# A ring of nine weight buffers, smaller rings for the second halves and one scatter count in the expert part of a transformer layer

## The chip, the cores and the metric

The kernel runs on one core of a Trainium2 chip. The core has TensorE (PE; the loading of its weights is listed apart as PEld), VectorE (DVE), ScalarE (ACT), GpSimd (POOL), SyncE (SP) and 16 DMA engines that the queues of SP and of POOL share. Time is device time of one execution in microseconds (us); the figure that counts is the median of several executions. The profile is of one further execution. TensorE's clock has two levels, 1.2 and 2.4 GHz; the profile gives the granted one as a share of the full level.

## The reference

One layer in float32 on 2048 tokens of width 512: a linear attention, then a mixture of experts. What the change touches is the second part:

```
logits = xf @ w_cls.T                         # 64 choices: 32 experts, 32 that do nothing
_, topk_idx = jax.lax.top_k(softmax(logits) + bias, K)        # K = 8
# every expert e takes at most CAP = 256 of its tokens
gu = jnp.einsum('ech,ehf->ecf', buf, w_gate_up)               # 512 -> 2 x 256
g, u = jnp.split(gu, 2, axis=-1)
y = jnp.einsum('eci,eih->ech', silu(g) * u, w_down)           # 256 -> 512
routed_out = jnp.einsum('tk,tkh->th', w_r, y_exp)             # back to the tokens, weighted
out = routed_out * (1.0 + w_z.sum(-1, keepdims=True))
```

Each expert has 1 MB of `w_gate_up` and 0.5 MB of `w_down`, 48 MB for the 32.

## The kernel before, in words

Three blocks follow each other: `attention`, `routing` and `experts`. All engines meet at the end of each.

In float32 each product is made of three matmuls on rounded operands: high by high, high by low, low by high. So every raw weight has to be split: ACT writes the high half into `w_h` (`split_high`, L1069), DVE writes raw minus high into `w_l` (`split_low`, L1076), in three parts for each expert.

`routing` (L631 to L1051) takes 16 chunks of 128 tokens through the output projection, the normalisation and the choice of experts. It writes the normalised tokens with their weights to `xn2d` in device memory, and at its end the lists of tokens: for expert e, column 2e of `si` holds its first 128 tokens and column 2e + 1 the next 128. Raw weights of experts 0 to 2 are loaded in this block (L751, L752).

`experts` runs over e = 0 to 31, each with a first half t = 0 and a second half t = 1 of 128 tokens. With these inputs only experts 0, 1, 11, 18, 25 and 27 have a second half. Every engine reads a flag from `si` and branches round the work of the second half where there is none (`both`). The order on each engine is the order in which the code is written:

- SP loads raw weights into a ring of three: up weights (`wgu`, L1137) and down weights (`wd`, L1139) of expert e wait until DVE has taken the low halves of expert e - 3.
- POOL first issues the gathers of experts 0 to 5, both halves (`gather`, L1155, an indirect DMA from `xn2d` into one of six buffers of `xg`). Then for each e: if there is no second half, a filler copy of 64 bytes (`no_scatter`, L1166) which raises the semaphore of the second scatter; the two gathers of expert e + 6, which wait for act(e); then `scatter` (L1174), an indirect DMA that adds `y` to `out`. Since it reads, adds and writes, the first scatter of expert e waits until all of expert e - 1 has landed. The block ends with POOL's waits for the last ones.
- PE, for each e: the transposes of a for e - 1 (`turn_a`, L1226), the transposes of the gathered tokens of e + 1 (`turn`, L1204, one PSUM bank for each half), the up products of e (`up`, L1217), the down products of e - 1 (`down`, L1238). Ahead of the loop stands turn(0).
- ACT, for each e: `a_high` of e - 1, `x_high` of e + 1 (both L1301), two parts of `w_high` of e + 2, `silu` of e (L1326), the third part, and `weigh` of e - 1 (L1338), which copies PSUM to `y`. y has four buffers for each half, so weigh(e) waits for the scatter of e - 4.
- DVE, for each e: `a_low`, `x_low` of e + 1, two parts of the low split of e + 2, `act` of e (L1269), the third part.

## Time and profile before

| what | us |
|---|---|
| median of three runs (1025.07 to 1026.66) | 1025.31 |
| span of the profiled execution | 1019.6 |
| median less that span | 5.7 |
| PE busy | 909.3 (89%) |
| DVE busy | 766.4 (75%) |
| ACT busy | 503.8 (49%) |
| POOL busy | 494.5 (48%) |
| mean granted clock of TensorE | 0.957 |

The shares are over all three blocks. Attention takes about half of the span, routing ends at 747 us, and the expert block takes the rest, 272 us. It has limits of its own, and must be read from its own rows. The profile's timeline gives each instruction's start and duration with the idle time before it in brackets and who ended it; the list of waits sums these; a view by stretches gives busy time, clock and DMA share in each.

### The profile page before, as it was taken

How to read it: one execution, taken by the hardware profiler on the slowest of the kernel's cores; microseconds unless marked ns; L12 is line 12 of the kernel's file. 1: busy time of each engine (PE TensorE's matmuls, PEld its weight loads, DVE VectorE, ACT ScalarE, POOL GpSimd, SP SyncE). 2: the span in 40 equal slices, each digit the busy share in tenths (PEclk: the TensorE clock that was granted, in tenths of full speed). 3: DMA queues.
4: the chain of work that ended last, by engine and by line, in shares of the span. 5: the costliest groups of instructions: out<-in, count | busy, mean ns of one | idle time of the engine just before them, and what ended most of it. 6: DMA issues, size and time to landing. Idle time of an engine off the chain costs nothing. (4 is left out here: it accounts for less than half of the span.)

```text
span 1019.6 us, 14540 instructions
## 1 busy us (share of the span) xinstructions
PE 909.3 (89%) x4377; PEld 736.6 (72%) x4377; DVE 766.4 (75%) x1821; ACT 503.8 (49%) x867; POOL 494.5 (48%) x420
## 2 busy tenths in 40 slices
PE   4789999999999999999799999999759988697960
PEld 3577888888888888888578888888547666475850
DVE  6977988888888888888877777776577967586730
ACT  5454555555555555554652222222237867575730
POOL 2466766666667666666500000000046456667652
PEclk9999999999999999999999999999859999798995
DMA  8001111111111111112653653431149999898743
GB/s 296 6 32 47 58 37 58 47 58 42 51 54 46 48 48 58 42 48 86 262 193 133 257 194 127 142 136 65 64 149 286 330 287 269 227 276 262 216 64 41
DMA packets 52759, 131.03 MB, mean 129 GB/s; under 512 B 12156, under 2 KB 14588, under 8 KB 46528
## 3 DMA queue, kind: packets, MB, share of 16 engines
q1 hardware_dynamic: 41248, 114.67, 32.1%
q0 software_dynamic: 11424, 15.29, 8.3%
q8 instruction: 43, 0.70, 0.3%
q14 instruction: 44, 0.36, 0.1%
HBM read 106.53 MB, written 35.91 MB: 140 GB/s over the span
## 5 line engine op out<-in xcount | busy, mean ns | idle before, releaser
L595 POOL TENSOR_TENSOR a_t<-a_t 128x512 f32<-128x512 f32 x80 | 105.1, 1314 | 101.8 <-DVE a_t L358 101.8
L1076 DVE TENSOR_TENSOR w_l<-raw,w_h 128x1024 fp32r<-128x1024 f32 x96 | 114.8, 1222 | 13.4 <-ACT w_h L1069 11.7
L604 POOL TENSOR_TENSOR a_fQ<-a_fQ,a_den 128x512 f32<-128x512 f32 x64 | 88.0, 1376 | 71.8 <-DVE a_den L396 71.8
L213 PE MATMUL a_PQ<-w_h,a_xT_h 128*128 128x512 f32 x384 | 106.7, 400 | 10.3 <-DVE w_l L345 9.6
L775 PE MATMUL r_PY<-w_h,r_o_h 128*128 128x512 f32 x256 | 106.5, 416 | 3.4 <-DVE r_o_l L866 3.4
L1046 POOL TENSOR_SCALAR r_vr<-r_mv 128x1 f32<-128x1 f32 x16 | 8.4, 525 | 205.3 <-DVE r_mv L877 205.3
L1174 POOL DMA_INDIRECT out<-m_y,si x38 | 66.0, 1736 | 78.9 <-DMA out<-m_y,si 51.7
L213 PE MATMUL a_PQ<-w_l,a_xT_h 128*128 128x512 f32 x384 | 103.7, 392 | 0.0
L213 PE MATMUL a_PQ<-w_h,a_xT_l 128*128 128x512 f32 x384 | 103.5, 392 | 0.0
L775 PE MATMUL r_PY<-w_h,r_o_l 128*128 128x512 f32 x256 | 101.9, 398 | 0.0
L1069 ACT ACTIVATE w_h<-raw 128x1024 fp32r<-128x1024 f32 x96 | 97.8, 1054 | 8.1 <-DMA m_ident<-in_cr 7.8
L775 PE MATMUL r_PY<-w_l,r_o_h 128*128 128x512 f32 x256 | 101.7, 397 | 0.0
L392 DVE CUSTOM_DVE_ANT_0 a_m<-a_fQ,a_z 128x128 f32<-128x128 f32 x256 | 100.4, 445 | 0.0
L611 POOL TENSOR_TENSOR a_A_l<-a_A,a_A_h 128x512 fp32r<-128x512 f32 x64 | 89.0, 1390 | 6.5 <-ACT a_A_h L480 6.5
L213 PEld LDWEIGHTS a_PQ<-w_h,a_xT_h 128*128 128x128 f32 x384 | 70.2, 190 | 25.5 <-issue 11.4
L357 DVE TENSOR_TENSOR a_t<-a_PQ,a_tab 128x512 f32<-128x512 f32 x80 | 55.0, 688 | 42.0 <-PE a_PQ L213 42.0
L213 PEld LDWEIGHTS a_PQ<-w_l,a_xT_h 128*128 128x128 f32 x384 | 72.7, 189 | 15.7
L213 PEld LDWEIGHTS a_PQ<-w_h,a_xT_l 128*128 128x128 f32 x384 | 72.7, 189 | 15.3
L494 ACT ACTIVATE a_t<-a_t 128x512 f32<-128x512 f32 x80 | 50.0, 626 | 67.6 <-POOL a_t L595 67.6
L1155 POOL DMA_INDIRECT m_xg<-xn2d,si x58 | 71.9, 1239 | 19.9 <-issue 16.8
L480 ACT ACTIVATE a_QT_h<-a_PT 128x512 fp32r<-128x512 f32 x64 | 38.1, 596 | 80.9 <-PE a_PT L221 80.9
L775 PEld LDWEIGHTS r_PY<-w_h,r_o_h 128*128 128x128 f32 x256 | 48.7, 190 | 12.7 <-issue 3.8
(169 smaller groups left out, 2184.7 us busy)
## 6 DMA issues: line engine op xcount, KB each, us to landing
raw<-in_wgu SPq DMA_DIRECT2D x32, 1024.0 KB
oT<-a_o SPq DMA_DIRECT2D x64, 256.0 KB, 2.4
raw<-in_wd SPq DMA_DIRECT2D x32, 512.0 KB
v_l<-oT SPq DMA_DIRECT2D x11, 1024.0 KB, 7.1
v_h<-oT SPq DMA_DIRECT2D x5, 1024.0 KB, 6.5
out<-r_x SPq DMA_DIRECT2D x18, 256.0 KB, 2.0
a_xin<-in_x SPq DMA_DIRECT2D x16, 256.0 KB, 3.0
v_l<-in_wq SPq DMA_DIRECT2D x4, 1024.0 KB, 12.6
```

The lines of the kernel that those rows point to most:

```text
L213: last = eng.matmul(bank[:, :], a[:, k, :], w[:, 4 * i + k, :], start=s == 0 and k == 0, stop=s == 2 and k == 3)
L357: eng.tensor_tensor(heads(t1[:, r % 2, :]), q, spread(tab[:, c % 2, 0, :]), ALU.mult)
L392: last = eng.tensor_tensor_reduce(m[:, cols], fQ[:, n % 3, cols], z[:, c % 2, g * P:(g + 1) * P], 1.0, 1e-6, ALU.mult, ALU.add, den[:, n % ...
L494: eng.activation(t2[:, r % 2, :], t1[:, r % 2, :], ACT.Relu, scale=-1.0).then_inc(sm["r"], 1)
L595: eng.tensor_tensor(t1[:, r % 2, :], t1[:, r % 2, :], t2[:, r % 2, :], ALU.add).then_inc(sm["xr"], 1)
L604: eng.tensor_tensor(q, q, den[:, n % 2, :].unsqueeze(2).broadcast_to([P, 4, P]), ALU.mult).then_inc(sm["fs"], 1)
L611: eng.tensor_tensor(A_l[:, n % 2, :], A[:, n % 2, :], f(A_h[:, n % 2, :]), ALU.subtract).then_inc(sm["Al"], 1)
L775: last = eng.matmul(PY[c % 2][:, :], a[:, c % 2, h * P:(h + 1) * P], b[:, h, :], start=h == 0 and s == 0, stop=h == NH - 1 and s == 2)
L1069: eng.activation(high, src, ACT.Copy).then_inc(sm["m_wh"], 1)
L1076: eng.tensor_tensor(low, src, high.bitcast(F32), ALU.subtract).then_inc(sm["m_wl"], 1)
L1155: eng.indirect_dma_start(xg[:, e % 6, t, :], None, xn2d[:, :], bass.IndirectOffsetOnAxis(ap=ids[:, i:i + 1], axis=0), bounds_check=T - 1, ...
L1174: eng.indirect_dma_start(out[:, :], bass.IndirectOffsetOnAxis(ap=si[:, i:i + 1], axis=0), y[:, e % 4, t, :], None, compute_op=ALU.add).the ...
```

## The change

Seven edits, most of them in `experts`:

1. The ring of raw weights has nine entries instead of three, and each entry holds the raw weights and their low halves; `w_l` is not a separate ring any more. Three entries are in the old `raw`, four in `v_l` with `w_l` (free when the last projection is done), one half in `v_h`, the rest in new tiles. `load_up` and `load_down` (after's L1065 to L1072) issue the loads. For e of 9 and more, the load of the up weights waits for both up products of e - 9, that of the down weights for both down products of e - 9.
2. In routing, SP issues the up weights of expert 7 in chunk 5. After the last chunk it waits for the last projection, issues the loads of experts 3 and 4, then the last store of routing weights, then experts 5 and 6. The rest of 7 and expert 8 follow in the expert block behind the load of `m_ident` and the first expert's gather.
3. The gather buffers are six for first halves (`xg0`) and three for second halves (`xg1`). POOL issues the first gather of e + 6 and the second gather of e + 3 in turn e; second gathers for 0 to 2 stand ahead of the loop.
4. `y` has four buffers for first halves and two for second ones. weigh(e, 1) waits for the scatters of e - 2.
5. One semaphore counts 32 for each expert. The filler copy is gone: a scatter without a second half adds 32 itself. The wait for expert e - 1 and the branch now stand ahead of the first scatter.
6. On PE, for e = 0 only, the up products come ahead of turn(1). ACT's wait for `m_ident` stands behind the first two parts of the high split of expert 1.
7. SP, not POOL, waits for the last scatter.

```diff
@@ routing, SP @@
-                        eng.dma_start(raw[e][:, 0:4, :], wgu[e]).then_inc(sm[f"m_wg{e}"], 16)
-                        eng.dma_start(raw[e][:, 4:6, :], wd[e]).then_inc(sm[f"m_wd{e}"], 16)
+                        load_up(sm, eng, ring, wgu, c - 2)
+                        load_down(sm, eng, ring, wd, c - 2)
+                    if c == 5:
+                        load_up(sm, eng, ring, wgu, 7)
...
+                eng.wait_ge(sm["r_y"], NC)
+                for e in (3, 4):
+                    load_up(sm, eng, ring, wgu, e)
+                    load_down(sm, eng, ring, wd, e)
                 store_w(NC - 1)
+                for e in (5, 6):
+                    load_up(sm, eng, ring, wgu, e)
+                    load_down(sm, eng, ring, wd, e)
@@ experts, SP @@
-                for e in range(3, NE):
-                    eng.wait_ge(sm["m_wl"], 3 * (e - 3) + 2)
-                    eng.dma_start(raw[e % 3][:, 0:4, :], wgu[e]).then_inc(sm[f"m_wg{e % 3}"], 16)
-                    eng.wait_ge(sm["m_wl"], 3 * (e - 3) + 3)
-                    eng.dma_start(raw[e % 3][:, 4:6, :], wd[e]).then_inc(sm[f"m_wd{e % 3}"], 16)
+                load_down(sm, eng, ring, wd, 7)
+                load_up(sm, eng, ring, wgu, 8)
+                load_down(sm, eng, ring, wd, 8)
+                for e in range(RING, NE):
+                    for t in range(2):
+                        eng.wait_ge(sm[f"m_gu{t}"], e - RING + 1)
+                    load_up(sm, eng, ring, wgu, e)
+                    for t in range(2):
+                        eng.wait_ge(sm[f"m_yd{t}"], e - RING + 1)
+                    load_down(sm, eng, ring, wd, e)
+                eng.wait_ge(sm["m_s"], 32 * NE)
@@ experts, POOL @@
+                def gather_second(e):
+
+                    if e >= NE:
+                        return
+                    if e >= 3:
+                        eng.wait_ge(sm["m_a1"], e - 2)
+                    else:
+                        eng.wait_ge(sm["m_xg"], e + 1)
+                    gather(e, 1)
...
                 for e in range(NE):
-                    no_scatter(e)
-                    if e + 6 < NE:
-                        gather(e + 6, 0)
-                        gather(e + 6, 1)
-                    scatter(e, 0)
+                    gather_first(e + 6)
+                    gather_second(e + 3)
+                    load_flag(eng, regs, e)
+                    if e >= 1:
+                        eng.wait_ge(sm["m_s"], 32 * e)
                     with eng.If_lt(regs[e % 7], T):
-                        scatter(e, 1)
-                eng.wait_ge(sm["m_s0"], 16 * NE)
-                for i in range(2):
-                    eng.wait_ge(sm[f"m_s1{i}"], 16 * (NE // 2))
+                        scatter(e, 0, 16)
+                        scatter(e, 1, 16)
+                    with eng.Else():
+                        scatter(e, 0, 32)
@@ experts, PE and ACT @@
                     both(eng, regs, e - 1, turn_a, "m_at1")
+                    if e == 0:
+                        both(eng, regs, 0, up, "m_gu1")
                     both(eng, regs, e + 1, turn, "m_xt1")
-                    both(eng, regs, e, up, "m_gu1")
+                    if e > 0:
+                        both(eng, regs, e, up, "m_gu1")
...
-                    if e >= 4:
-                        eng.wait_ge(sm["m_s0" if t == 0 else f"m_s1{e % 2}"], 16 * (e - 3 if t == 0 else e // 2 - 1))
+                    if e >= (2 if t else 4):
+                        eng.wait_ge(sm["m_s"], 32 * (e - 1 if t else e - 3))
```

On SP, at the seam of routing and experts, the order before is this (L754 stores padding rows, L730 the routing weights of the last chunk, L1133 the identity for the transposes):

```order
L754 DMA out<-r_x 128x512 x2
L730 DMA xn2d<-r_w 128x32
L716 UNCONDITIONAL_BRANCH
L1131 UNCONDITIONAL_BRANCH
L1133 DMA m_ident<-in_cr 128x128
L1137 DMA raw<-in_wgu 128x2048
L1139 DMA raw<-in_wd 128x1024
```

and in the changed kernel this (L1067 is an up load, L1072 a down load):

```order
L755 DMA out<-r_x 128x512 x2
L1067 DMA v_l<-in_wgu 128x2048
L1072 DMA v_l<-in_wd 128x1024
L1067 DMA v_l<-in_wgu 128x2048
L1072 DMA v_l<-in_wd 128x1024
L730 DMA xn2d<-r_w 128x32
L1067 DMA v_l<-in_wgu 128x2048
L1072 DMA v_l<-in_wd 128x1024
L1067 DMA v_l<-in_wgu 128x2048
L1072 DMA v_l<-in_wd 128x1024
L716 UNCONDITIONAL_BRANCH
L1172 UNCONDITIONAL_BRANCH
```

Four experts' loads, 6 MB, have moved ahead of the end of routing, two of them ahead of the last small store.

On POOL, one turn of the loop of experts is this before (L1116 reads the flag, L1163 and L1187 branch on it):

```order
L1116 TENSOR_LOAD si
L1163 COMPARE_AND_BRANCH
L1163 UNCONDITIONAL_BRANCH
L1166 DMA m_spare<-in_cr 1x16x1
L1165 UNCONDITIONAL_BRANCH
L1155 DMA m_xg<-xn2d,si 128x544 x2
L1174 DMA out<-m_y,si 2304x512
L1187 COMPARE_AND_BRANCH
L1174 DMA out<-m_y,si 2304x512
L1187 UNCONDITIONAL_BRANCH
```

and in the changed kernel (m_xg0 and m_y0 are first halves, m_xg1 and m_y1 second halves; the gathers are those of e + 6 and e + 3):

```order
L1196 DMA m_xg0<-xn2d,si 128x544
L1196 DMA m_xg1<-xn2d,si 128x544
L1157 TENSOR_LOAD si
L1235 COMPARE_AND_BRANCH
L1221 DMA out<-m_y0,si 2304x512
L1221 DMA out<-m_y1,si 2304x512
L1235 UNCONDITIONAL_BRANCH
L1221 DMA out<-m_y0,si 2304x512
L1238 UNCONDITIONAL_BRANCH
```

The copy is gone, the branch stands ahead of the scatters, and the second gather is for an expert three turns nearer.

## Rows read from the trace of the kernel before

**Rows 1.** POOL's timeline: start, duration, instruction, idle time before it and its releaser.

```profile
775.11 1.83 POOL L1174 DMA_INDIRECT out<-m_y,si  x1 [3.08 <-ACT m_y L1338]
...
838.64 1.62 POOL L1174 DMA_INDIRECT out<-m_y,si  x1 [1.72 <-DMA out<-m_y,si]
...
860.86 1.63 POOL L1174 DMA_INDIRECT out<-m_y,si  x1 [2.25 <-DMA out<-m_y,si]
...
867.49 1.61 POOL L1174 DMA_INDIRECT out<-m_y,si  x1 [1.85 <-DMA out<-m_y,si]
...
873.44 1.15 POOL L1155 DMA_INDIRECT m_xg<-xn2d,si  x1 [0.30 <-issue]
879.36 1.62 POOL L1174 DMA_INDIRECT out<-m_y,si  x1 [4.77 <-issue]
...
884.59 1.63 POOL L1174 DMA_INDIRECT out<-m_y,si  x1 [0.30 <-issue]
...
889.88 2.16 POOL L1174 DMA_INDIRECT out<-m_y,si  x1 [0.30 <-issue]
...
896.91 1.62 POOL L1174 DMA_INDIRECT out<-m_y,si  x1 [1.56 <-DMA out<-m_y,si]
...
911.61 1.63 POOL L1174 DMA_INDIRECT out<-m_y,si  x1 [1.99 <-DMA out<-m_y,si]
...
941.54 1.93 POOL L1174 DMA_INDIRECT out<-m_y,si  x1 [0.30 <-issue]
...
985.12 1.57 POOL L1174 DMA_INDIRECT out<-m_y,si  x1 [3.35 <-DMA out<-m_y,si]
...
992.75 1.58 POOL L1174 DMA_INDIRECT out<-m_y,si  x1 [3.62 <-issue]
...
997.75 1.57 POOL L1174 DMA_INDIRECT out<-m_y,si  x1 [2.87 <-DMA out<-m_y,si]
...
1007.43 1.57 POOL L1174 DMA_INDIRECT out<-m_y,si  x1 [2.59 <-DMA out<-m_y,si]
```

**Rows 2.** PE's timeline where it waits for the gathers of expert 18.

```profile
880.76 1.11 PE L1204 MATMUL m_PX<-m_ident,m_xg 128*128 128x128 f32 x4 [7.71 <-DMA m_xg<-xn2d,si]
882.20 1.11 PE L1204 MATMUL m_PX<-m_ident,m_xg 128*128 128x128 f32 x4 [0.33 <-DMA m_xg<-xn2d,si]
```

**Rows 3.** The view by stretches: busy times, then granted clock, DMA share, GB/s.

```profile
880.00:890.00 10.00, 8.92 (x33) 6.99 (x33) 4.92 (x6) 5.05 (x8) 8.18 (x9) 0.64 0.56 79
```

**Rows 4.** DMA from 775 to 965 us: a queue's share, and its issues.

```profile
q1 hardware_dynamic: 7393, 40.12, 59.4%
...
raw<-in_wgu SPq DMA_DIRECT2D x25, 1024.0 KB
```

**Rows 5.** ACT's timeline: silu of expert 0, second half.

```profile
764.99 0.39 ACT L1326 ACTIVATE m_s<-m_PG 128x256 f32<-128x256 f32 x1 [2.41 <-PE m_PG L1217]
```

**Rows 6.** DVE's timeline at the same place: low split of expert 2.

```profile
760.68 2.35 DVE L1076 TENSOR_TENSOR w_l<-raw,w_h 128x1024 fp32r<-128x1024 f32 x2
```

**Rows 7.** ACT's timeline: the copies of y of experts 16, 17, 23 and 27.

```profile
889.35 0.60 ACT L1338 ACTIVATE m_y<-m_PY 128x512 f32<-128x512 f32 x1
...
897.24 0.60 ACT L1338 ACTIVATE m_y<-m_PY 128x512 f32<-128x512 f32 x1
...
940.79 0.60 ACT L1338 ACTIVATE m_y<-m_PY 128x512 f32<-128x512 f32 x1
...
968.32 0.60 ACT L1338 ACTIVATE m_y<-m_PY 128x512 f32<-128x512 f32 x1
```

**Rows 8.** POOL's timeline: the first gather of all.

```profile
748.60 1.29 POOL L1155 DMA_INDIRECT m_xg<-xn2d,gi  x1 [18.40 <-DVE m_xg L1278]
```

**Rows 9.** PE's timeline: the transposes that it releases.

```profile
752.45 1.08 PE L1204 MATMUL m_PX<-m_ident,m_xg 128*128 128x128 f32 x4 [5.82 <-DMA m_xg<-xn2d,gi]
```

**Rows 10.** The instructions of L1130, the end of the expert block: count, shortest/median/longest ns.

```profile
L1130 POOLq DRAIN  x1: 7176/7176/7176, 1012.2 to 1012.2; - x1
```

**Rows 11.** SP's timeline: the last store of routing weights.

```profile
739.98 0.33 SPq L730 DMA_DIRECT2D xn2d<-r_w  x1
```

More of the change, by code:

```diff
@@ L628, in _, with routing @@
                         rstd(c + 1)
-def routing(nc, sm, x, wo, wc, bias, consts, oT, xn2d, out, gi, si, raw, wgu, wd, w_h_, w_l_, v_h, v_l):
+def routing(nc, sm, x, wo, wc, bias, consts, oT, xn2d, out, gi, si, ring, wgu, wd, w_h_, w_l_, v_h, v_l):
     with ExitStack() as ctx:
@@ L1103, in experts, with xg, landed, y @@
         PY = [ps("PY0"), ps("PY1")]
+        ring = ring + [(v_h[:, 20:24, :], raw[:, 0:2, :], w_h[:, 20:24, :], low[:, 0:2, :]),
+                       (raw[:, 2:6, :], raw[:, 6:8, :], low[:, 2:6, :], low[:, 6:8, :])]
+        def xg(e, t):
+            return xg1[:, e % 3, :] if t else xg0[:, e % 6, :]
+        def landed(e, t):
+            return (sm[f"m_g1{e % 3}"], 16 * (e // 3 + 1)) if t else (sm[f"m_g0{e % 6}"], 16 * (e // 6 + 1))
+        def y(e, t):
+            return y1[:, e % 2, :] if t else y0[:, e % 4, :]
         def f(ap):
@@ L1284, in _ @@
                 both(eng, regs, 0, x_low, "m_xTl1")
-                for i in range(2, 6):
-                    clear(i)
+                clear(2)
                 w_low(1, (2,))
@@ L1313, in w_high @@
                     for part in parts:
-                        split_high(sm, eng, raw, w_h, e, part)
+                        split_high(sm, eng, ring, w_h, e, part)
                 def x_high(e, t):
@@ L1367, in build @@
         si = ctx.enter_context(nc.sbuf_tensor("si", [P, 64], U32))
-        raw = [ctx.enter_context(nc.sbuf_tensor(f"raw{i}", [P, 6, 512], F32)) for i in range(3)]
-        routing(nc, sm, x, wo, wc, bias, cr, oT, xn2d, out, gi, si, raw, wgu, wd, w_h, w_l, v_h, v_l)
-        experts(nc, sm, wgu, wd, xn2d, out, gi, si, raw, cr, w_h, w_l)
+        with nc.sbuf_tensor("raw", [P, 18, 512], F32) as raw:
+            pass
+        low = ctx.enter_context(nc.sbuf_tensor("low", [P, 18, 512], F32R))
+        ring = [(v[:, i:i + 4, :], v[:, i + 4:i + 6, :], w[:, i:i + 4, :], w[:, i + 4:i + 6, :])
+                for v, w, n in ((raw, low, 3), (v_l, w_l, 4)) for i in range(0, 6 * n, 6)]
+        ring7 = ring + [(v_h[:, 20:24, :], None, None, None)]
+        routing(nc, sm, x, wo, wc, bias, cr, oT, xn2d, out, gi, si, ring7, wgu, wd, w_h, w_l, v_h, v_l)
+        experts(nc, sm, wgu, wd, xn2d, out, gi, si, ring, cr, w_h, w_l, v_h)
 def kernel(L0_attn_x, L0_attn_Wq, L0_attn_Wk, L0_attn_Wv, L0_attn_Wo, L0_ffn_w_cls, L0_ffn_bias,
```

115 lines of the change are left out of this document (61 added, 54 removed).

## The prediction

> **What bounds the kernel now.** I read the chain of waits first: it ends in the expert block, on POOL, in a strict alternation of a scatter and the wait for its landing. So I went to POOL's timeline [rows 1] and numbered its 38 scatters; six experts (0, 1, 11, 18, 25, 27) have two, the others one. S(e) is the start of expert e's first scatter: S(0) 775.11, S(7) 838.64, S(10) 860.86, S(14) 889.88, S(17) 911.61, S(21) 941.54, S(27) 985.12, S(31) 1007.43. Each but the first waits for the one before to land; that is the chain, 232.3 us for 31 steps, and all else that I cost is asked for what it does to it.
>
> What a step costs depends on the other queue. At the end, where no weights are loaded, a step after one scatter takes 4.95 (992.75 to 997.75 and on, mean of three is 4.9) and one after two scatters 7.63 (985.12 to 992.75). Earlier the same steps take 7.03 (889.88 to 896.91) and 11.87 (867.49 to 879.36). The exception stands between: 5.23 and 5.29 (879.36 to 889.88). There PE had waited 7.7 us for the gathers of expert 18 [rows 2], no up weights had been used, SP's loads had stopped with it, and the DMA engines were busy for only 0.56 of that stretch [rows 3]. So loads slow the chain, and a stalled PE speeds it up. SP's queue takes 59.4% of 775 to 965, 112.9 us, for 25 experts, 4.5 us each [rows 4]. The chain's excess over idle steps is 232.3 - 25 x 4.95 - 6 x 7.63 = 62.8, or 0.56 us for each us of loads.
>
> PE is ahead of POOL, by up to four experts, and waits only where the buffers of y or of the gathers end its lead. At expert 18 that wait ends when the gathers issued behind S(11) have landed, seven turns earlier.
>
> **The ring of nine.** It moves loads. By S(0) experts 3 to 8 and the up weights of 9 have been issued, and what is left then is some 22.3 experts, 100 us, against 112.9 before. At 0.56 that is 7.3 us less in the chain, if POOL can use it. The loads run on at one expert per turn of PE as now, so no step of the middle gets cheaper by itself; the saving lies where loads end earlier, or PE stands.
>
> **The start, +5 us (0 to +9).** PE now does up(0) before turn(1). ACT and DVE have kept their order: x_high(1) and the splits of expert 2 stand before silu(0) and act(0). Before, x_high(1) was done early, and silu followed up(0) at once: 764.99, released by PE [rows 5], when DVE's two splits (2.35 us from 760.68 [rows 6]) were over. In the changed kernel they start after turn(1), so between up(0) and turn_a(0) come two turns (0.55 each, 1.11 at the lower clock [rows 2]), two x_high (0.6 each, the price of a copy of this shape [rows 7]), the splits (2.35), about 4.7. For lack of turn(1) up(0) starts 1.1 to 2.2 earlier; I take 1.3. And PE has stood for 4 us, after which it may run at the lower level as in 880 to 890 (granted 0.64 [rows 3]): another 1 to 3. The loads of experts 5 to 8 and of `m_ident` are in SP's queue as the first gathers start. Without them a gather lands 2.5 us after its issue (748.60 + 1.29 to 752.45 [rows 8, 9]); under load that of 873.44 + 1.15 took 7.6 to 882.20. This may cost 0 to 5; I take 0.5, nearer to the idle row, since only some of these loads are still in flight then. Sum: 4.7 - 1.3 + 1.1 for the clock + 0.5 = 5. If act(0) is not held up after all, 0.
>
> **The first seven experts, -3 us.** The steps keep their prices while PE runs. But PE must now stop at turn(11) until the second gather of 11, issued behind S(7), and with it the loads stop. The last two steps before S(7) then go at 5.25, not at 7: -3.
>
> **The smaller rings, +5.2, +4.2 and -0.6 us.** This is the part that I weigh most. turn(e) for a double expert stands ahead of up(e - 1) and down(e - 2). With gather(e, 1) three turns ahead, POOL issues it behind S(e - 4), two turns short of needing y(e - 2). For e = 11: S(7) + 1.6 for the scatter, 0.3, 1.1 for the first gather, 0.3, 1.0: issued by +4.4; landed 3 later (2.5 idle, 7.6 loaded; the loads are quiet, so the near end), +7.5. From the second turn at 882.20 to the copy of y(16) at 889.35 [rows 7] it was 7.15, at half the clock for part of it, and 0.9 more to a scatter: S(9) = S(7) + 15.5. The next y came 7.9 later (897.24), so S(10) = S(7) + 23.4, against 22.2 before. POOL idles about 4 us of that, which is where the lighter queue would have paid. Then PE runs without a stop until turn(18), loads and all. S(10) to S(14) is three steps at 7.0 and a double at 11.9, 33.0, against 29.0 before, which had the two quick ones. Cycle 7 to 14: +5.2. Cycle 14 to 21: S(17) +23.4 against 21.7, then 33.0 less 0.5 (loads run out) against 29.9: +4.2. From S(21), where the loads are over: y(23) is copied so that S(23) = +15.5, the y of 23 to 27 follow in before's spacing, 27.5 (940.79 to 968.32), which is PE's own work, so S(27) = +43.0 against 43.6; then the idle chain, 22.3 as now. -0.6: the loads are gone from here and nothing is gained, because PE is the limit. The y ring of two for second halves ends no wait here: weigh(11, 1) needs the landing of 9, which is S(10).
>
> **Filler copies and one count, 0 us (-1 to +4).** The copy ends no wait: POOL idles 1.56 to 3.62 before most scatters [rows 1], and a shorter queue of its own only lengthens that. Where it goes straight on (0.30 idle before 884.59, 889.88, 941.54) a step takes 5.23 to 5.29, so 0.3 above an idle one can go, at three places. Against that the branch now lies between landing and scatter; no row prices it there. Its bound is the 0.30 that POOL leaves between two instructions, on the dozen steps that still wait for a landing.
>
> **The last wait on SP, -3.3 us (0 to -3.4).** S(31) is at 1007.43, issued by 1009.00. POOL then waits for it, and only at 1012.2 starts a DRAIN of 7.18 us [rows 10], which ends at 1019.4. With the wait on SP the DRAIN may start at 1009.0 and end at 1016.2, after the landing. If it can't start before the landing, 0. The Trainium skill ("VectorE: DVE Perf Modes", section "The DRAIN you can't avoid") says that the DRAINs at a program's start and end are boilerplate of about 12 ns on all five engines. The row speaks against it here. By the page nothing could be gained from this move, and the sum would end at 1036; that stands apart from the terms above.
>
> **The sum.** S(31) = 1007.4 + 5 - 3 + 5.2 + 4.2 - 0.6 = 1018.2. Scatter 1.57, DRAIN 7.18, 0.2 of meeting: the span ends at 1027.1 against 1019.6, +7.5. With the 5.7 between median and span: 1032.8, so 1033.
>
> **Rivals.**
> *The lighter queue pays in full* (faster). What decides is whether PE stalls reach POOL. If the gather lands at 2.5 and PE comes back at full clock, y(e - 2) is ready as POOL wants it and the cycles cost nothing. Then -7.3 holds, the start costs 3 or 4, the end gives 3.3: 1025.3 - 7.3 + 3.5 - 3.3 = 1018. For it: 0.56 fits both the loaded and the quick steps above. Against: PE needed 7.15 from the second turn, and 10 us is all that two idle steps leave.
> *They cancel* (no change). One cycle in three costs as above (3 us), the start 4, the first seven give 3, the tail 1, the end 3.3 : 1025.
> *A late start* (slower still). SP's last store of routing weights went out at 739.98 [rows 11]; experts 5 and 6 are issued behind it and behind what is left of 3 and 4. At 4.5 us each they occupy the engines until 750 or later, and `m_ident` lies behind them in SP's queue. If each of the first gathers takes 7.6 and not 2.5, PE starts 5 us later: 1038. It decides from the point where turn(0) is later than 754.
>
> **How the numbers follow.** Forecast 0.46 (1026 to 1039: steps under load 6.7 to 8, the start 3 to 8, the end 0 to -3.4); lighter queue 0.28 (1011 to 1022); cancel 0.12; late start 0.14 (up to 1045). The range that leaves out 2 in 10 is 1015 to 1041. 0.2% is about what a measurement of this kernel tells from no change, 2 us: faster 0.28, same 0.12, slower 0.60.
>
> **What would show it.** In the changed profile: first scatter at 780, its silu held behind two high splits; PE waits for a second gather at experts 11, 18 and 25, some 10 us each, and after each the scatter waits for ACT's copy and not for a landing; S(14) - S(7) near 56; no loads after about 945; POOL's DRAIN starting within 2 us of the last scatter. I am wrong if scatters still wait for landings alone, if S(0) stays at 775, or if steps cost under 6.5 while SP loads.

## The result, and the profile after

| | kernel before | changed kernel |
|---|---|---|
| median of the runs | 1025.99 us (1025.07 to 1027.77) | 1043.08 us (1041.73 to 1043.75) |
| span of the profiled execution | 1019.6 us | 1040.8 us |
| ratio to before, with its 95% interval | 1 | 1.0175 (1.0148 to 1.0202) |

The change makes the kernel 17 us slower. The prediction said slower, but at 1033 with 1041 as its upper end it was 10 us low. The span tells more than that: 1027.1 was predicted and 1040.8 measured, 13.7 apart. The 5.7 us that the prediction put between median and span is 2.3 in the changed kernel, because the profiled execution of before was faster than its kernel's median by some 4 us. The stretches below are read against that fast execution, so their sum (24.1, or 21.2 with the earlier start) is more than the 17 of the medians.

I read the changed profile as the one before: first POOL's timeline, for the starts of the scatters that [rows 1] gives for before. Columns: start, duration, instruction, in brackets the idle time before it and what ended it. These are S(0), S(7), S(8), S(10), S(14), S(21) and S(31).

```profile
776.21 1.83 POOL L1221 DMA_INDIRECT out<-m_y,si  x1 [7.14 <-ACT m_y L1388]
...
841.50 1.62 POOL L1221 DMA_INDIRECT out<-m_y,si  x1 [1.47 <-DMA out<-m_y,si]
...
847.17 1.62 POOL L1221 DMA_INDIRECT out<-m_y,si  x1 [1.39 <-DMA out<-m_y,si]
...
863.55 1.68 POOL L1221 DMA_INDIRECT out<-m_y,si  x1 [2.91 <-ACT m_y L1388]
...
902.47 1.63 POOL L1221 DMA_INDIRECT out<-m_y,si  x1 [2.56 <-DMA out<-m_y,si]
...
963.24 1.62 POOL L1221 DMA_INDIRECT out<-m_y,si  x1 [1.20 <-DMA out<-m_y,si]
...
1031.72 1.55 POOL L1221 DMA_INDIRECT out<-m_y,si  x1 [4.12 <-DMA out<-m_y,si]
```

The block begins with SP's issue of `m_ident`, at 747.74 before and here at

```profile
744.88 0.33 SPq L1174 DMA_DIRECT2D m_ident<-in_cr  x1
```

so 2.9 us earlier. That start lies between 743.4 and 748.9 in the kernels below, with no pattern, and I read the block from there:

| us | before | after | after less before | predicted |
|---|---|---|---|---|
| block's start to S(0) | 27.4 | 31.3 | +4.0 | +5 |
| S(0) to S(7) | 63.5 | 65.3 | +1.8 | -3 |
| S(7) to S(14) | 51.2 | 61.0 | +9.7 | +5.2 |
| S(14) to S(21) | 51.7 | 60.8 | +9.1 | +4.2 |
| S(21) to S(31) | 65.9 | 68.5 | +2.6 | -0.6 |
| S(31) to the span's end | 12.2 | 9.1 | -3.1 | -3.3 |

The waits of PE and POOL in the expert block come next: us in total, times, longest.

```profile
PE m_PX L1252 <- DMA m_xg<-xn2d,si: 58.1, 6, 20.8
...
POOL out L1221 <- DMA out<-m_y,si: 77.2, 21, 7.5
POOL out L1221 <- ACT m_y L1388: 38.8, 10, 7.1
```

PE stands 58.1 us for gathers, against 23.0 in twelve waits before; nearly all of it is three waits, at experts 11, 18 and 25, the places that the prediction named. These are the rows of PE's timeline:

```profile
848.39 1.12 PE L1252 MATMUL m_PX<-m_ident,m_xg 128*128 128x128 f32 x4 [20.80 <-DMA m_xg<-xn2d,si]
...
909.28 1.11 PE L1252 MATMUL m_PX<-m_ident,m_xg 128*128 128x128 f32 x4 [16.74 <-DMA m_xg<-xn2d,si]
...
970.26 1.11 PE L1252 MATMUL m_PX<-m_ident,m_xg 128*128 128x128 f32 x4 [16.83 <-DMA m_xg<-xn2d,si]
```

Each stop ends some 7 us after S(7), S(14), S(21), and of the scatters behind it S(9), S(10), S(16), S(17) and S(23) to S(26) wait for ACT's y and not for a landing. With S(0) and S(4) that makes ten such waits, where before had one. Each stop lasts 17 to 21 us; the prediction had said 10. What the stops do to the loads is seen in the view by stretches, as [rows 3] (busy times, then granted clock, DMA share, GB/s), for 30 us around the first stop and for the 35 us after it:

```profile
805.00:835.00 30.00, 18.54 (x78) 13.62 (x78) 17.46 (x22) 15.95 (x24) 12.87 (x10) 0.88 0.88 263
...
865.00:900.00 35.00, 26.08 (x120) 19.38 (x118) 24.76 (x31) 23.90 (x36) 18.02 (x13) 0.94 0.97 306
```

The second row holds steps of 8.7, 13.0 (two scatters) and 10.4 us. Lastly the end of the chain of waits (start, duration, what), where no loads run:

```profile
1012.89 0.04 POOLq L1235
1012.93 0.61 issue
1013.54 0.23 POOLq L1157
1013.76 4.62 DMA out<-m_y,si
1018.38 0.03 issue
1018.41 0.05 POOLq L1235
1018.46 0.62 issue
1019.08 0.22 POOLq L1157
1019.30 5.86 DMA out<-m_y,si
```

L1235 is the compare-and-branch on the expert's flag. It takes 0.04 to 0.05, but 0.61 passes behind it before POOL's sequencer goes on, and both now stand between the landing (1018.38) and the next scatter (1019.30). These rows are of experts without a second half, for which the branch is taken, to the other arm. For expert 27, which has one and falls through, the same chain has 0.77 from the compare to the scatter, against 0.89 above:

```profile
1004.96 0.04 POOLq L1235
1005.00 0.72 issue
1005.73 0.64 POOL out L1221
```

So the branch costs nearly as much when it isn't taken. From the landing's last signal to the next scatter's start it is 0.89 to 0.96 in the changed kernel where the branch is taken, 0.79 to 0.83 where it isn't, and 0.26 to 0.27 in a1 (below), where the branch is over before the landing.

The kernel before has the same 0.61 in its chain, at the branch ahead of a filler copy, where it costs nothing since POOL then waits for the landing anyway:

```profile
1003.00 0.61 issue
1003.60 0.04 POOLq L1173
1003.64 0.09 issue
1003.73 1.11 POOL m_spare L1166
1004.84 2.35 issue
1007.19 0.05 POOLq L1187
```

The Trainium skill ("Advanced Engine Details and Errata", section "Control Flow Timing") gives about 108 ns for a compare-and-branch and 51 ns for an unconditional one. By the rows the compare itself is shorter, and the whole is five to six times as long: 0.65 to 0.7 where the branch is taken and some 0.55 where it isn't.

### The profile page after: what moved, and what is told of

Read it like the earlier page. It is cut to its first block and busy times, and to the rows that moved or that the text cites. A ratio compares the mean times of both kernels' runs of the same rounds, so it can differ in the third digit from the quotient of the medians.

```text
span 1040.8 us, 14465 instructions
## 1 busy us (share of the span) xinstructions
PE 906.2 (87%) x4377; PEld 736.3 (71%) x4377; DVE 764.1 (73%) x1818; ACT 503.2 (48%) x867; POOL 476.5 (46%) x394
## 3 DMA queue, kind: packets, MB, share of 16 engines
q1 hardware_dynamic: 41248, 114.67, 31.1%
q0 software_dynamic: 10592, 15.29, 8.6%
## 5 line engine op out<-in xcount | busy, mean ns | idle before, releaser
L213 PE MATMUL a_PQ<-w_h,a_xT_h 128*128 128x512 f32 x384 | 106.7, 400 | 10.1 <-DVE w_l L345 9.4
L1252 PE MATMUL m_PX<-m_ident,m_xg 128*128 128x128 f32 x152 | 26.0, 301 | 66.2 <-DMA m_xg<-xn2d,si 58.1
L1315 DVE TENSOR_TENSOR m_xT_l<-m_PX,m_xT_h 128x512 fp32r<-128x512 f32 x38 | 26.1, 691 | 71.7 <-ACT m_xT_h L1353 71.3
L1252 PEld LDWEIGHTS m_PX<-m_ident,m_xg 128*128 128x128 f32 x152 | 18.3, 152 | 71.3 <-DMA m_xg<-xn2d,si 59.7
```

The costliest lines, as they stand in the source:

```text
L213: last = eng.matmul(bank[:, :], a[:, k, :], w[:, 4 * i + k, :], start=s == 0 and k == 0, stop=s == 2 and k == 3)
L1252: last = eng.transpose(PX[t][:, k * P:(k + 1) * P], xg(e, t)[:, k * P:(k + 1) * P], ident[:, :])
```

## Experiments

Each ratio is to the kernel before, measured beside it on the same chip, with its 95% interval; 0.001 is 1 us. It isn't the quotient of two medians, and differs from it by up to 0.003 (b1). Where two ratios are compared, the uncertainty is the root of the sum of the squares of their intervals' halves. The table is an overview; S are starts of scatters as above, in the profiled execution.

| kernel | median us | ratio (95%) | start to S(0) | S(0) to S(31) | S(31) to end |
|---|---|---|---|---|---|
| before | 1025.99 | 1 | 27.4 | 232.3 | 12.2 |
| after | 1043.08 | 1.0175 (1.0148, 1.0202) | 31.3 | 255.5 | 9.1 |
| a1 | 1032.26 | 1.0075 (1.0047, 1.0103) | 31.2 | 245.7 | 9.2 |
| b1 | 1039.49 | 1.0161 (1.0115, 1.0208) | 27.3 | 251.0 | 12.3 |
| a2 | 1031.81 | 1.0072 (1.0037, 1.0107) | 28.2 | 247.2 | 9.2 |
| a3 | 1019.39 | 0.9942 (0.9912, 0.9973) | 30.1 | 232.3 | 9.1 |
| c1 | 1037.28 | 1.0140 (1.0074, 1.0206) | 31.0 | 248.5 | 9.2 |
| c2 | 1016.55 | 0.9923 (0.9886, 0.9960) | 30.7 | 227.8 | 9.0 |
| c3 | 1024.74 | 0.9997 (0.9966, 1.0028) | 30.4 | 237.7 | 9.0 |
| b2 | 1022.26 | 0.9992 (0.9955, 1.0029) | 27.6 | 239.7 | 10.2 |
| d1 | 1011.09 | 0.9847 (0.9780, 0.9914) | 32.6 | 219.9 | 9.1 |
| d2 | 1026.31 | 1.0004 (0.9967, 1.0041) | 31.1 | 237.2 | 9.0 |
| d3 | 1019.42 | 0.9942 (0.9906, 0.9977) | 26.4 | 235.7 | 10.6 |
| d4 | 977.90 | 0.9518 (0.9453, 0.9583) | 30.2 | 189.5 | 9.0 |
| e1 | 1011.08 | 0.9852 (0.9812, 0.9891) | 28.3 | 224.2 | 9.2 |
| e2 | 1042.30 | 1.0160 (1.0117, 1.0202) | 27.6 | 252.0 | 12.3 |
| e3 | 1023.25 | 0.9982 (0.9958, 1.0007) | 27.1 | 245.5 | 12.4 |
| e4 | 1019.82 | 0.9944 (0.9919, 0.9968) | 27.3 | 229.3 | 9.1 |
| f1 | 1020.13 | 0.9952 (0.9923, 0.9981) | 27.6 | 233.6 | 9.2 |
| f2 | 1021.34 | 0.9971 (0.9937, 1.0006) | 30.1 | 236.2 | 9.2 |

One execution's chain scatters by several us about its kernel's median, so sizes below go by the ratios, and single traces only show what is late.

### The branch: a1, b1, d2

a1 is the changed kernel with the wait for the landing moved into both arms, behind the branch:

```
-                    if e >= 1:
-                        eng.wait_ge(sm["m_s"], 32 * e)
                     with eng.If_lt(regs[e % 7], T):
+                        if e >= 1:
+                            eng.wait_ge(sm["m_s"], 32 * e)
                         scatter(e, 0, 16)
                         scatter(e, 1, 16)
                     with eng.Else():
+                        if e >= 1:
+                            eng.wait_ge(sm["m_s"], 32 * e)
                         scatter(e, 0, 32)
```

> The changed kernel with one thing altered: POOL's wait for the landing of expert e - 1 stands inside both arms of the branch, so the branch is taken while the landing is still awaited. Nothing else differs. Theory 'branch on the path': in the changed kernel's chain each landing is followed by 0.04 us of branch and 0.61 us of nothing before the next scatter is issued, and 21 scatters wait for a landing; 21 x 0.65 = 13.7 us go, some of it back into waits for y: 1029 to 1033, and the last steps take 4.95 instead of 5.6. Rival 'the single count': the 32 that one scatter adds, or the shared semaphore, makes the landing late: then nothing changes, 1041 to 1045. Rival 'small rings only': the steps are set by PE's waits for second gathers: under 4 us, 1039 or more.

b1 does the reverse to the kernel before: its two waits for landings are taken out of `scatter` and placed ahead of a branch whose arms hold the scatters.

```
...
-                    scatter(e, 0)
+                    if e >= 1:
+                        eng.wait_ge(sm["m_s0"], 16 * e)
+                        eng.wait_ge(sm[f"m_s1{(e - 1) % 2}"], 16 * ((e + 1) // 2))
                     with eng.If_lt(regs[e % 7], T):
+                        scatter(e, 0)
                         scatter(e, 1)
+                    with eng.Else():
+                        scatter(e, 0)
```

> The kernel before with one thing altered: POOL waits for the landing of expert e - 1 ahead of the branch on the second half, and both arms issue the first scatter. Filler copies, two counts and all rings stay. Theory 'branch on the path': every step pays 0.65 more at no change in landings; the chain bounds this kernel in nearly all of its 31 steps: 16 to 20 us, 1042 to 1046, and the last steps take 5.6. Rivals 'single count' and 'small rings': 1025 to 1028.

Both came out as the branch theory has it; b1's median is 2.5 us short of its range, its ratio is inside (16.1). Taking the branch off the path gives the changed kernel 0.0100 back, 10 us; putting it on costs the kernel before 0.0161. In a1's timeline the idle steps at the end are again those of before (4.94 from 1016.92 to 1021.86, in the changed kernel 5.54 to 6.75):

```profile
1012.00 1.55 POOL L1221 DMA_INDIRECT out<-m_y,si  x1 [3.46 <-DMA out<-m_y,si]
1016.92 1.55 POOL L1221 DMA_INDIRECT out<-m_y,si  x1 [3.38 <-DMA out<-m_y,si]
1021.86 1.55 POOL L1221 DMA_INDIRECT out<-m_y,si  x1 [3.38 <-DMA out<-m_y,si]
```

d2 puts the wait back ahead of the branch in d1 (below), where 28 of 31 scatters wait for a landing.

> d1 with the changed kernel's order on POOL put back: the wait for the landing stands ahead of the branch. This is the changed kernel but for the gather ring (six, not three) and one slot of weights less. Theory (0.65 us on each step that waits for a landing, and here some 30 of 31 do, more than in the changed kernel, where ten waited for y): 13 to 19 us above d1, a ratio of 1.004 to 1.009 to the kernel before; so the wide gather ring alone would not have made the change faster. Rival (the branch costs the 11 us seen before whatever the rest): 1.000 to 1.002. Second rival (hidden by PE's lead, now that PE isn't stopped): under 5 us above d1, 0.995.

It costs 0.0157 there, with an uncertainty of 0.008. By the traces the branch adds 0.55 to 0.7 to each step that waits for a landing, and there are fewer of those where PE is late too (21 in the changed kernel, 28 in d1). That this makes the 10 differ from the 16 is my reading: the times alone hardly tell the two apart. That d2 ends level with before also says that the wide gather ring alone would not have made the change faster.

### The small ring for second gathers: a3, c1, c2, e2

a3 is a1 with six buffers for second gathers, four for the second halves of y, and seven slots for weights:

```
-RING = 9
+RING = 7
...
-        xg1 = sb("xg1", [P, 3, XW])
+        xg1 = sb("xg1", [P, 6, XW])
-        y1 = sb("y1", [P, 2, D])
+        y1 = sb("y1", [P, 4, D])
...
-                    gather_second(e + 3)
+                    gather_second(e + 6)
...
```

> a1 with a ring of seven (experts 3 to 6 still loaded before the expert block, 7 on when 0 is done), and with the room that this frees used for six gather buffers and four y buffers for second halves, as in the kernel before; second gathers stand six turns ahead again. Theory 'small rings': PE's waits at experts 11, 18 and 25 (20.8 us the longest) fall to 8 or less, and the stretches from scatter 7 to 14 and 14 to 21 get 5 us shorter each than in a1: 1018 to 1023. Rival 'loads rule': the time follows the load volume in the expert block, which is two experts larger than in a1: 1 to 5 us above a1.

c1 is a3 with both small rings back (`xg1` 3, `y1` 2), c2 is a3 with `y1` at 2 alone.

> The changed kernel with the branch off the path (a1), and the weights' ring of seven in place of nine; second halves stay in rings of three (gathers) and two (y). Beside a3 it tells what the small rings cost, beside a1 what the two extra slots bring. Theory (the small rings stop PE, and that costs the chain its 5 us in two of the cycles, a3 being 13 us below a1 for that reason): 1032 again, within 2 us of a1, since the slots 8 and 9 only move two experts' loads. Rival (what a3 won came from its lighter load at the start of the block, slots 8 and 9 being filled right when the first gathers run): 1020 to 1024, near a3.

> a3 (ring of seven, gathers of second halves six ahead, second halves of y in four buffers), with y1 back at two buffers. The gather ring alone is then wide. My theory (only the gather ring stops PE, and the y ring of two ends no wait): 1019 to 1021, as a3. Rival (the two buffers of y make ACT wait for a landing, which holds its queue and with it PE): 1024 to 1030.

c1 and c2 differ in the gather ring alone: 1.0140 against 0.9923, 22 us. The ring of two for y costs nothing (c2 is at or below a3), as predicted. c1's expectation was half met: it isn't near a3, but it is 6.5 thousandths above a1, with an uncertainty of 7, so that the time doesn't show whether slots eight and nine bring anything. The traces show what they can do: c1's last load goes out at 984.10, a1's at 951.12 (c2's, where PE isn't stopped, at 953.87). With seven slots the stops of PE put off the loads, with nine they don't, and part of the 22 us is that. PE's waits for gathers in c1, and then in c2:

```profile
PE m_PX L1243 <- DMA m_xg<-xn2d,si: 55.5, 7, 18.2
```

```profile
PE m_PX L1242 <- DMA m_xg<-xn2d,si: 7.7, 4, 2.8
```

e2 gives the kernel before the small gather ring and nothing else:

```
+                    n = 3 if t else 6
...
-                        xg[:, e % 6, t, :], None, xn2d[:, :],
+                        xg[:, e % n, t, :], None, xn2d[:, :],
...
                     if e + 6 < NE:
                         gather(e + 6, 0)
-                        gather(e + 6, 1)
+                    if e + 3 < NE:
+                        gather(e + 3, 1)
```

> The kernel before with one edit, the gather ring of the changed kernel: second halves in three buffers, gathered three experts ahead; everything else as before (loads, filler copies, two counts, last wait on POOL). Prediction's price for the small ring: +5.2, +4.2 and -0.6, so 1034. Theory now (c1 and c2 differ by 22 us in this alone, because a stopped PE also stops the loads, which follow its splits, and they then lengthen steps to the end): 15 to 22 us, 1040 to 1047.

It comes out 16 us above before, not 9. Its parts are +6.5 for S(7) to S(14), +6.7 for S(14) to S(21), and +7.6 from there on, where the prediction had -0.6. There each stop of PE puts off the loads too, which follow the splits; its last load goes out at 989.45, 34 us later than before, so loads run beside its steps up to S(26), in before up to S(24). The changed kernel, whose last load goes out at 952.38, has none beside its steps from S(21) on.

### What loads cost: c3, d4, d1

c3 is a3 with the loads of experts 3 and up issued as in the kernel before, by the splits of e - 3 (none of them ahead of the block):

```
-                for e in (3, 4):
-                    load_up(sm, eng, ring, wgu, e)
-                    load_down(sm, eng, ring, wd, e)
...
-                for e in range(RING, NE):
+                for e in range(3, NE):
+                    eng.wait_ge(sm["m_wl"], 3 * (e - 3) + 2)
...
```

> a3 with no load ahead of the expert block beyond the first three experts: up and down weights of e are issued when those of e - 3 have been split, as in the kernel before. The ring, the gathers, the y buffers, the count and the last wait are those of a3. If each microsecond of loads in the block costs the chain 0.56 us, four more experts at 4.5 us each cost 10 us: 1029 to 1030. Rival (the loads' place costs nothing, the chain's excess over idle steps has other reasons): 1018 to 1021. Between them, 3 to 6 us, if the early loads slow the blocks ahead or the first gathers by part of what they save.

Four experts' loads ahead of the block are worth 5.5 (against a3) to 7.4 us (against c2), each with an uncertainty of 4 to 5, between the two theories: 0.3 to 0.4 us for each us of loads, not 0.56. d4 takes the same question to its end: it is c2 without the up and down loads of experts 7 to 31, so their products are of other weights and its output is not the layer's; all other work is still done.

```
-                    load_up(sm, eng, ring, wgu, e)
+                    eng.sem_inc(sm[f"m_wg{e % RING}"], 16)
...
```

> c2 without the loads of experts 7 to 31: their splits read what is left in the ring, so the products of these experts are of other weights; every split, matmul, gather and scatter is still done. Theory (weights' loads in the block lengthen the round trip of a scatter): landing-bound steps fall to 4.9 to 5.3 everywhere and the chain to PE's own pace of 5.5 for a half, 200 us or less from the first scatter to the last, against 228 in c2: 985 to 992. Rival (the steps are long for another reason, PE's pace or the first gathers): 1008 to 1016.

977.9 is below both theories, with 38.3 us less from S(0) to S(31) than in c2: about 0.34 for each of the 112 us that 25 experts' loads take at [rows 4]'s 4.5. The steps of experts 7 to 16 lie at 5.1 to 7.5, and POOL waits for a landing only ten times; the rest is PE's pace. The same stretch before and in d4, with PE's busy time first, then its clock, the DMA share and the rate last:

```profile
775.00:940.00 165.00, 139.55 (x613) 105.63 (x612) 118.25 (x146) 113.99 (x172) 103.46 (x84) 0.94 0.91 270
```

```profile
775.00:940.00 165.00, 159.84 (x744) 122.34 (x744) 137.06 (x172) 134.32 (x205) 122.99 (x82) 1.00 0.48 70
```

PE goes from 0.85 to 0.97 busy. The loads do lengthen the steps, and below them the next bound is PE, which may hide part of what loads cost. Lastly d1, the candidate for a kernel better than both: c2 with an eighth slot of weights, the up weights of expert 7 being loaded in routing and its down weights behind `m_ident`, as in the changed kernel.

```
-RING = 7
+RING = 8
...
+        with nc.sbuf_tensor("m_raw", [P, 2, 512], F32) as raw:
+            pass
+        low = sb("low", [P, 2, 512], F32R)
+        ring = ring + [(v_h[:, 20:24, :], raw[:, 0:2, :], w_h[:, 20:24, :], low[:, 0:2, :])]
```

> c2 (gathers of second halves six ahead, y ring of two for them, branch off the path) with the weights' ring at eight in place of seven; the memory of the two y buffers pays for it. Theory (each expert whose loads go ahead of the block takes some 1.9 us off the chain, a quarter of what four of them brought between c3 and c2): 2 us below c2, a ratio to the kernel before of 0.990. Rival (the gain ends where PE's own work becomes the limit, or the eighth load delays the first gathers): 0.992 to 0.995, as c2 or above.

The one slot brought 0.0076 and not 0.002, though the intervals allow 0 to 0.015 (with e1, which has the same ring, the mean is 0.0073 with an uncertainty of 0.005); what it adds beside one early load is that SP may run a further expert ahead (last load issued at 939.54, in c2 at 953.87). d1's PE waits but once, 0.9 us, for these gathers. At 1011.09, 1.5% below before, d1 and its sister e1 are the fastest kernels of the study.

### The start: a2, e1, f1, f2

All four change the order of PE at expert 0: a2, e1 and f1 are a1, d1 and c3 with the turn of expert 1 first again; f2 is e4 (below) with the changed kernel's order.

```
-                    if e == 0:
-                        both(eng, regs, 0, up, "m_gu1")
                     both(eng, regs, e + 1, turn, "m_xt1")
-                    if e > 0:
-                        both(eng, regs, e, up, "m_gu1")
+                    both(eng, regs, e, up, "m_gu1")
```

> a1 with PE's old order in the first turn: turn(1) ahead of up(0). Theory 'silu(0) held up by x_high(1) and the splits of expert 2': the first scatter comes 4 us earlier after the start of the block (27.4 instead of 31.3 us) and the total is 2 to 4 us below a1. Rival 'the gathers of expert 1 land late behind the loads of experts 5 to 8': turn(1) waits, the first scatter is no earlier, same total as a1 or more.

> d1 with PE's first two steps in the order of the kernel before: the turn of expert 1 ahead of the up product of expert 0. The first scatter comes 3 us earlier after the block's start (29.5, not 32.6). Theory (with PE no longer stopped by the gather ring the chain is bound by landings from the first scatter on, so that an earlier start is kept): 3 us below d1, a ratio of 0.982 to the kernel before. Rival (as with a2 beside a1, the chain gives it back: an earlier start only lies deeper in the loads): 0.985, as d1.

> c3 (ring of seven, but loads issued as in the kernel before; wide gathers; one count; last wait on SP) with PE's first two steps in the order of the kernel before. c3 is 0.5% above e4, which has the same count, end, gathers and load rule; what is left between them is PE's order at expert 0 and the place where the low halves lie. Theory A (the new order costs its 3 us where loads follow the splits, so that nothing gives them back): 0.5% below c3, a ratio of 0.994. Theory B (the order is worth nothing, as a2 and e1 showed; the ring's places or the noise of one chip against the next make the difference): 0.998 to 1.001.

> e4 (the kernel before with one count, no copies, last wait on SP) with the new order on PE at expert 0 alone: the up product of 0 ahead of the turn of 1. The first scatter comes 3 to 4 us later after the block's start. Theory A (late by 3, and nothing gives it back): a ratio of 0.997 to 0.999 beside e4's 0.9944. Theory B: 0.993 to 0.996, as e4.

Each time the first scatter moved by 2.8 to 4.3 us, as expected. With early loads nothing of it is seen in the time (a2 -0.0003, e1 +0.0005), but with uncertainties of 4.5 and 8 us, which don't exclude 3. Where loads follow the splits the differences are 0.0045 and 0.0027, with an uncertainty of 4.2 us each; the mean of the two, 3.6 us, is just outside its own (some 3). So the order is worth 3 to 4 us in those kernels. That it is worth less in the changed one is suggested, not shown.

### Copies, the count and the last wait: b2, d3, e3, e4

b2 is the kernel before with the waits for the last landings on SP:

> The kernel before with one edit: the waits for the landing of the last scatters stand on SP, not on POOL. POOL's DRAIN of 7.2 us then starts within 1 us of the last scatter's issue and runs beside its landing. Theory: 3.1 us less, 1022.9. Rival (a DRAIN started ahead of the landing takes as much longer, as the 9.05 us in the changed kernel hint): 1024 to 1026.

Its ratio decides nothing, neither for the 3.1 us nor for the rival. d3 is the kernel before with one count and no copies, the branch off the path as in a1:

```
-                    with eng.If_lt(regs[e % 7], T):
-                        eng.wait_ge(sm["m_xt1"], e + 1)
-                    with eng.Else():
-                        eng.dma_start(spare[0:1, e % 2, :], consts[0:1, 0:16]).then_inc(sm[f"m_s1{e % 2}"], 16)
...
-                        y[:, e % 4, t, :], None, compute_op=ALU.add).then_inc(sm["m_s0" if t == 0 else f"m_s1{e % 2}"], 16)
+                        y[:, e % 4, t, :], None, compute_op=ALU.add).then_inc(sm["m_s0"], done)
```

> The kernel before with the fifth edit alone: one count for the scatters, no filler copies, the waits for m_s inside both arms of the branch so that it lies off the path; the last wait stays on POOL. Theory (the copy ends no wait on POOL, and a shorter queue there only lengthens its idle time): 1024 to 1026 beside 1025, within 0.2%. Rival (the copy's issue or its packets stood between a landing and the next gather or scatter, 0.3 at 10 to 15 steps): 3 to 5 us less. Rival the other way: the branch with its 0.61 us comes ahead of a scatter that waits for nothing, at the three or four places where POOL goes straight on: 2 us more.

I had put 0 on this; it is 5.8 thousandths faster. e3 puts the copies back into d3, with nobody waiting for them; e4 is d3 with the last wait on SP.

> d3 (the kernel before with one count, and the branch off the path) with the filler copies put back; nothing waits for them now. Theory (what d3 won lies in the copies: 45 small packets each on the gathers' and scatters' queue, 1.15 us of POOL, and 1.6 us more in POOL's last DRAIN): the ratio goes from 0.994 back to 0.999 to 1.001. Rival (it won by one wait in place of two on each scatter, and by y's buffers coming free one count earlier): 0.994 to 0.996, with the DRAIN at 7.2 again.

> d3 with the last wait on SP as well: the two small edits together, on the kernel before. From the last scatter to the span's end the kernel before takes 12.2 us, b2 (wait on SP) 10.2, d3 (no copies) 10.6, the changed kernel 9.1. Theory (both shorten the same tail; together 3.1 us, not 1.6 + 3.1): 9.1 from the last scatter to the end, 1.5 us below d3, ratio 0.9925 to 0.993. Rival (the move is worth the whole 3.1 us on top of d3's): 0.991, with 7.5 us from the last scatter to the end.

e3 goes back to 0.9982. Against d3 and e4 together (0.9943) the copies cost 3.9 us, just outside an uncertainty of 3.3; the 1.8 that is left for the count is inside the interval. (A copy is 32 packets in the whole block, 11424 and 10592 in the software queue for 26 copies. The 45 of e3's expectation came from a window in which before had two scatters more.) e4 isn't measurably below d3. The tail is clear in the traces. POOL's last DRAIN in b2, d3, e3 and e4, count and ns, then its start:

```profile
L1130 POOLq DRAIN  x1: 9996/9996/9996, 1014.6 to 1014.6; - x1
```

```profile
L1130 POOLq DRAIN  x1: 5542/5542/5542, 1011.5 to 1011.5; - x1
```

```profile
L1130 POOLq DRAIN  x1: 7180/7180/7180, 1021.0 to 1021.0; - x1
```

```profile
L1130 POOLq DRAIN  x1: 9153/9153/9153, 1003.7 to 1003.7; - x1
```

With copies in the block and after the landing it takes 7.18 ([rows 10], e3, also b1 and e2), without them 5.54. Started with the last scatter, which itself takes 1.55 there, it takes 10.0 and 9.2. So the copies cost the tail 1.6 of their 3.9, and the move to SP gives 2.0 with copies and 1.5 without; together 3.1. The changed kernel's row says the same:

```profile
L1171 POOLq DRAIN  x1: 9052/9052/9052, 1031.5 to 1031.5; - x1
```

## Why the prediction was wrong

**What held.** The bound, the places of the three stops, the releaser of the scatters behind them (ACT's copy), and S(10) = S(7) + 23.4: measured 22.1, and 23.3 in a1. The first gathers didn't come late: turn(0) is at 750.31, so that the rival of a late start falls by its own sign (754). The start: silu of expert 0 stood behind the splits (763.42, 3.4 us after PE had ended up(0)), S(0) 4 us later. SP's last load at 952.4 (945 was forecast), the DRAIN beside the last scatter, the ring of two for y at no cost.

**The branch, 0 with a bound of 0.30 times a dozen steps: measured 10 us.** This is the step that failed outright. The bound was the 0.30 that POOL leaves between two instructions on its timeline, but a branch doesn't stand there, since it isn't counted as busy. The chain of waits of the same profile does show it, 0.61 behind a branch that happened to be hidden. The prediction said that no row prices it; one did. It is 0.65 a step, and 21 steps wait for a landing in the changed kernel, so that 13.7 is about the most it could cost; a1 shows 10, with an uncertainty of 4.

**The small gather ring, +8.8: measured 16 (e2) to 22 us (c1 against c2), and 17 in the changed kernel's own surroundings.** The mechanism was right, S(7) to S(10) too; the mis-sized term is what follows. I costed S(10) to S(14) at 33.0 from loaded steps of before (7.0 and 11.9). It took 38.9, in a1 37.6; four branches are 2.6 of the 38.9. The rest lies in the rows that I chose. They were low ones: in the same trace of before the thirteen steps after one scatter at a DMA share of 0.9 or more take 6.1 to 10.1, 7.8 in the mean, and the three after two scatters 11.9 to 12.4, which makes 35.6 where I had 33.0. After the stop, PE, loads and gathers catch up together, at a share of 0.97 and 306 GB/s (0.94 and 277 in 895 to 920 of before, where the 7.0 came from). I took that for the cause, and it is part of it at most. Over the sixteen traces that have loads and no branch on the path, a step after one scatter that waits for the landing takes 8.0 in the mean at a share of 0.90 to 0.96 and 8.6 above that, while single ones run from 5.4 to 12 in both bands.

The cycle from S(21) is no miss of this term: the changed kernel's loads were over, and without the branch the stretch is 1.5 shorter than before (a1, 64.4), where -0.6 was forecast. The +2.6 of the table is the branch. e2's and c1's late loads belong to their smaller rings of weights. What the ring costs beside nine slots no run isolates. The nearest is d2, the changed kernel with the wide gather ring and one slot less: it is 17 us below the changed kernel, with an uncertainty of 5.

**The lighter queue, -3 in the first seven and nothing later: worth more, but only in part seen.** S(0) to S(7) was to lose 3 and gained 1.8, of which the branch explains 2.0 (a1: 63.3, as before). Quick steps came with the stop (5.76 and 5.67, one on each side of S(7); in a1 5.23 and 5.05), but other steps got longer by as much. Yet over the whole block early loads are worth 5.5 to 7.4 for four experts (c3). I had let them pay only where PE stands. The rival that had them pay in full priced them at 7.3, near that size, but by the 0.56 us of chain for each us of loads, which would have been 10 in c3 and which c3 and d4 put at 0.3 to 0.4: that the sizes meet is luck. What it also had wrong is that the stops don't cost anything.

**The start, +5.** In the trace +4.0; in the time nothing is seen in a2, to within 4.5 us. The chain behind may have given it back, since I had added a delay at its head as if each later step were fixed; no run shows that it did.

**Copies and count, 0: measured -4 to -6.** They ended no wait on POOL, as predicted. But each copy is a transfer in the queue of the gathers and scatters (32 packets), and POOL's DRAIN is 1.6 longer for them. I priced only the issue. How the other 2 us come about no run shows.

**The last wait, -3.3.** The tail did become 3.1 shorter, but for two reasons: 1.5 from the move and 1.6 from the copies. The sum was right by accident.

The kernels form a ladder from before to after, one edit a rung (ratios, thousandths):

| rung | edit | step | uncertainty |
|---|---|---|---|
| before to e4 | no copies, one count, last wait on SP | -5.6 | 2.5 |
| e4 to f1 | weights' low halves in a ring of seven, loads timed as before | +0.8 | 3.8 |
| f1 to c3 | up(0) ahead of turn(1) | +4.5 | 4.2 |
| c3 to c2 | four experts' loads ahead of the block; y ring of two | -7.4 | 4.8 |
| c2 to c1 | gather ring of three | +21.7 | 7.6 |
| c1 to a1 | two more slots | -6.5 | 7.2 |
| a1 to after | branch on the path | +10.0 | 3.9 |

The steps sum to the 17.5 by construction. Off the ladder the same edits give other sizes: the gather ring 16 in the kernel before, the branch 16 in the kernel before and in d1, the order 0 in a1 and d1. That points to prices which depend on their company, but none of these differences is clear of its uncertainty. What stays open is whether early loads pay through the length of a landing or through PE's lead, and why the eighth slot brought more than its share of loads.

## What to carry to other kernels

Between a wait and the transfer that it releases, put nothing that could stand ahead of the wait: a branch there cost 10 to 16 us in 31 steps. A ring that is cut to pay for another must be asked how many turns later its refill goes out, and behind which wait on the issuing engine it is queued: taking three slots from a small ring cost 16 to 22 us, while two more of a big one brought 6.5, give or take 7. A ring of eight with the gathers left alone, and the branch and the copies out of the way, gave 1.5% over before. For the price of a step take all rows of its kind, not one. And look in the chain of waits of the profile at hand for the short pieces between two rows: one of the two prices that decided this case stood there, hidden.

## What the runs showed of the hardware

- On POOL the compare of a branch takes 0.04 to 0.05 us, but the branch lengthens the way from a landing to the next scatter from 0.27 us (a1) to 0.89 to 0.96 where it is taken and to 0.79 to 0.83 where it isn't (changed kernel).
- The DRAIN that ends the block on POOL is long, and differs with what was issued before it: 5.5 to 7.2 after the landing, 9.0 to 10.0 started with the last scatter. The Trainium skill ("VectorE: DVE Perf Modes", section "The DRAIN you can't avoid") puts the boilerplate ones at the program's ends at about 12 ns on all engines. At the program's start the trace of before has 0.007 to 0.010 on four engines and 0.174 on POOL. Whether the page means the one at the block's end too isn't shown; no row of POOL's is near 12 ns.
- A scatter's step is 4.7 to 5.1 with no loads and a landing ahead of it (the last three steps of before and of a1). With loads the single steps scatter widely: the sixteen traces without a branch on the path have means of 7.6 at a DMA share of 0.7 to 0.9, 8.0 at 0.90 to 0.96 and 8.6 above that. The share is itself taken over the step, so this doesn't show which makes which; d4, which has no loads, has 4.9 to 5.3 in the seven steps after one scatter that wait for a landing.
